# The last passes of an attention pipeline in an order of their own, with half of a later product among them, and GpSimd's gathers in another order

## The diff under test

- GpSimd: two of its last low parts of the first experts' weights move behind a first gather each; the early gathers of tiles 0 and 1 have another order; in the loop, `residual_rows(t)` stands ahead of `gather(t + 3)` where it stood behind `gather(t + 4)`; the splits of the second experts' first weights start one pass earlier.
- SyncE: in passes up to 5 the queries, keys and values are stored ahead of the loading of attention results, not behind it.
- TensorE in pass 1: keys and values are projected ahead of the turning of tile 0's queries and keys.
- All engines: the passes from 7 on are written out stage by stage in an order of their own. `gate_up(0, 0)` stands among them, and waits for the low parts of four tiles alone. The projected rows of tiles 4 to 7 go to another PSUM bank.

```diff
@@ -442,6 +442,10 @@
         FIRST = 0
+        def projected_rows(t):
+            return psum[:, 4 if t < TILES - 4 else 3, D:2 * D]
         def among(t):
@@ -594,19 +598,29 @@
                                  ctx_flat[t, im, :].rearrange("(q f) -> q f", f=D)).then_inc(cx1_loaded[t % 2], 16)
-            for t in range(TILES + 2):
+            for t in range(TILES - 1):
                 if among(t - 1):
                     load_queries_and_keys(t - 1)
-                    if among(t + 1):
-                        load_values(t - 1)
+                    load_values(t - 1)
                 if among(t - 2):
                     move_results(t - 2)
-                if among(t - 1) and not among(t + 1):
-                    load_values(t - 1)
+                if t < TILES - 2:
+                    store_qkv(t)
                 if among(t - 2):
                     load_results(t - 2)
-                if among(t):
+                if t == TILES - 2:
                     store_qkv(t)
+            load_queries_and_keys(TILES - 2)
+            load_values(TILES - 2)
+            store_qkv(TILES - 1)
+            move_results(TILES - 3)
+            load_queries_and_keys(TILES - 1)
+            load_results(TILES - 3)
+            move_results(TILES - 2)
+            load_values(TILES - 1)
+            load_results(TILES - 2)
+            move_results(TILES - 1)
+            load_results(TILES - 1)
             def next_w1(e, u):
@@ -999,10 +1013,22 @@
                                         ).then_inc(cx1_ready, 1)
+            def scaled_moments(t):
+                steps.wait()
+                moments_of(stats_z, moments_z, var_z)
+                scale_residual(t)
+            def stream_moments(t):
+                finish_stream(t)
+                steps.wait()
+                row_stats(H[:, t, :], stats_h)
+                steps.wait()
+                moments_of(stats_h, moments_h, var_h)
             def add_residual(t):
                 ve.wait_ge(residual_ready, t + 1)
-                nc.vector.tensor_tensor(Z[t % 2][:], psum[:, 4, D:2 * D], residual[t % 3][:], ALU.add).then_inc(z_ready, 1)
+                nc.vector.tensor_tensor(Z[t % 2][:], projected_rows(t), residual[t % 3][:], ALU.add).then_inc(z_ready, 1)
             def scale_residual(t):
@@ -1023,20 +1049,18 @@
                                         ).then_inc(n3_ready, 1)
-            for t in range(-1, TILES + 4):
+            for t in range(-1, TILES - 1):
                 if among(t):
                     final_rows(t - 4)
-                if among(t + 1):
-                    combine(t + 1, range(TOP0 - 1, -1, -1))
-                    ve.wait_ge(combined, t + 2)
-                    row_stats(H[:, t + 1, :], stats_n)
+                combine(t + 1, range(TOP0 - 1, -1, -1))
+                ve.wait_ge(combined, t + 2)
+                row_stats(H[:, t + 1, :], stats_n)
                 if among(t - 2):
                     scale_heads(t - 2)
-                if among(t + 1):
-                    steps.wait()
-                    moments_of(stats_n, moments_n, var_n)
+                steps.wait()
+                moments_of(stats_n, moments_n, var_n)
                 if among(t - 3):
@@ -1058,6 +1082,35 @@
                     shift_scores(t - 1)
+            def residual_stats(t):
+                add_residual(t)
+                ve.wait_ge(z_ready, t + 1)
+                row_stats(Z[t % 2][:], stats_z)
+                scaled_moments(t)
+            new_rows(TILES - 1)
+            final_rows(TILES - 5)
+            residual_stats(TILES - 4)
+            add_qkv_bias(TILES - 1)
+            scale_heads(TILES - 3)
+            key_pairs(TILES - 2)
+            stream_moments(TILES - 4)
+            largest_scores1(TILES - 2)
+            shift_scores(TILES - 2)
+            final_rows(TILES - 4)
+            scale_heads(TILES - 2)
+            key_pairs(TILES - 1)
+            largest_scores1(TILES - 1)
+            shift_scores(TILES - 1)
+            residual_stats(TILES - 3)
+            stream_moments(TILES - 3)
+            scale_heads(TILES - 1)
+            final_rows(TILES - 3)
+            for t in range(TILES - 2, TILES):
+                residual_stats(t)
+                stream_moments(t)
+                final_rows(t)
             ve.wait_ge(sig_ready, 1)
@@ -1338,8 +1391,7 @@
                     load_table(ACT.Sqrt)
-                if among(t + 1):
-                    root_of(t + 1, var_n, moments_n, dev_n, root_n)
+                root_of(t + 1, var_n, moments_n, dev_n, root_n)
                 if among(t - 1):
@@ -1347,6 +1399,46 @@
                     load_table(ACT.Exp)
+            def root_z_of(t):
+                root_of(t, var_z, moments_z, dev_z, root_z)
+            def root_h_of(t):
+                root_of(t, var_h, moments_h, dev_h, root_h)
+            def final_copies(t):
+                copy_final_rows(t)
+                high_final_rows(t)
+            exponentials1(TILES - 3)
+            copy_results(TILES - 4)
+            copy_rows(TILES - 1)
+            copy_probs1(TILES - 3)
+            load_table(ACT.Sqrt)
+            root_z_of(TILES - 4)
+            copy_queries(TILES - 2)
+            root_h_of(TILES - 4)
+            load_table(ACT.Exp)
+            exponentials1(TILES - 2)
+            copy_probs1(TILES - 2)
+            final_copies(TILES - 5)
+            copy_queries(TILES - 1)
+            copy_results(TILES - 3)
+            exponentials1(TILES - 1)
+            load_table(ACT.Sqrt)
+            copy_probs1(TILES - 1)
+            root_z_of(TILES - 3)
+            copy_results(TILES - 2)
+            root_h_of(TILES - 3)
+            final_copies(TILES - 4)
+            root_z_of(TILES - 2)
+            final_copies(TILES - 3)
+            root_h_of(TILES - 2)
+            copy_results(TILES - 1)
+            final_copies(TILES - 2)
+            root_z_of(TILES - 1)
+            root_h_of(TILES - 1)
+            final_copies(TILES - 1)
             act.wait_ge(logits_copied, TILES)
@@ -1409,7 +1501,7 @@
                 scatter(t)
-            with pool.Fori(0, E0 // 2 - 1) as i:
+            with pool.Fori(0, E0 // 2 - 2) as i:
                 for u in range(2):
@@ -1470,29 +1562,28 @@
             pool.wait_ge(weights_ready, 1)
-            for k in (7, 6, 5, 4, 3):
-                gather_early(0, k)
-            for k in (2, 1, 0):
-                gather_early(1, k + 5)
-                gather_early(0, k)
-            for k in reversed(range(5)):
-                gather_early(1, k)
+            for u in range(2):
+                gather_early(u, TOP0 - 1)
+                low_weights(E0 - 2 + u, u)
+            for t, k in ((0, 6), (0, 5), (0, 4), (1, 6), (0, 3), (1, 5), (1, 4), (0, 2), (0, 1), (0, 0),
+                         (1, 3), (1, 2), (1, 1), (1, 0)):
+                gather_early(t, k)
             for k in reversed(range(TOP0)):
             pool.wait_ge(late_loaded, 16 * len(late))
-            for t in range(-1, TILES + 4):
-                if among(t + 4) and t + 4 > 2:
-                    gather(t + 4)
+            for t in range(TILES + 4):
                 if among(t):
                     residual_rows(t)
+                if among(t + 3):
+                    gather(t + 3)
                 if among(t - 4):
                     ins.then_inc(pool_setup, 1)
-                if among(t - TILES) and t < TILES + 2:
-                    split_weights(t - TILES, 0, t - TILES, False)
+                if TILES - 1 <= t <= TILES:
+                    split_weights(t - TILES + 1, 0, t - TILES + 1, False)
             with pool.Fori(0, (E1 - 2) // 2) as i:
@@ -1737,6 +1828,8 @@
                 pe.wait_ge(qk_loaded[t % 2], 64 * (t // 2 + 1))
+                if t >= TILES - 2:
+                    pe.wait_ge(z_ready, TILES - 3)
                 for n in range(2):
@@ -1748,10 +1841,10 @@
                     pe.wait_ge(cx1_ready, t)
-                if t >= 2:
+                if 2 <= t < TILES - 2:
                     pe.wait_ge(z_ready, t - 1)
                 if t >= 3:
-                    pe.wait_ge(logits_copied, t - 2)
+                    pe.wait_ge(logits_copied, t - 2 if t < TILES - 2 else t - 3)
                 for g in range(KD):
@@ -1787,10 +1880,12 @@
                     pe.wait_ge(z_ready, t)
-                product(psum[:, 4, D:2 * D], [(CXT1[t % 2][:, g, :], wo1[:, g, :]) for g in range(KD)]).then_inc(projected1, 1)
+                product(projected_rows(t), [(CXT1[t % 2][:, g, :], wo1[:, g, :]) for g in range(KD)]).then_inc(projected1, 1)
             def turn_final_rows(t):
                 pe.wait_ge(n3_ready, t + 1)
+                if t > 0:
+                    pe.wait_ge(logits_copied, t)
                 for f in range(KD):
@@ -1802,42 +1897,6 @@
                         ).then_inc(logits_ready, 1)
-            for t in range(TILES + 4):
-                if among(t):
-                    turn_rows1(t)
-                if among(t - 2):
```

(96 more changed lines are left out.)

## The program it belongs to

```python
h = tok(x)
h = h + attn0(layernorm(h))
h = h + experts0(layernorm(h))                # top 8 of 32, capacity 256
# second attention
n = layernorm(h); Q, K, V = n @ wq + bq, n @ wk + bk, n @ wv + bv
Q, K, V = (a.reshape(B * 16, S, 16) for a in (Q, K, V))   # a plain reshape mixes tokens and heads
ctx = softmax(Q @ K.T / 4) @ V
out = ctx.reshape(B, S, E) @ wo + bo + n
h = h + layernorm(out) * gamma + beta
# second experts
n = layernorm(h); s = sigmoid(n @ router_w.T)
comb = top2_weights(s + corr)                 # best group of 2, then best 2 experts
h = h + sum_e comb[:, e] * down_e(silu(n @ gate_e) * (n @ up_e)) + shared(n)
```

## Baseline

| what | before |
|---|---|
| time, median of 3 runs | 532.71 us (530.52 to 534.66) |
| the profiled execution's own time | 530.3 us |
| its span in the trace | 528.5 us |
| busy: PE, DVE, ACT, POOL | 413.6, 361.5, 252.2, 242.9 us |
| busy of PE in 280 to 300, 300 to 320, 320 to 340, 340 to 360 us | 6.42, 7.85, 8.52, 13.79 us of 20 |
| busy of POOL in the same stretches | 15.11, 15.42, 16.29, 16.05 us of 20 |
| granted TensorE clock in the same stretches | 0.57, 0.63, 0.67, 0.76 |
| chain that ended last, by engine | PE 43%, DVE 27%, issue 11%, DMA 7%, POOL 5% |

### One profiled run, no edit

The page is one execution under the profiler, slowest core; times in us unless marked ns, Lnnn a source line. Parts: engine busy times, 40 slices in busy tenths (PEclk is TensorE's granted clock), DMA queues, the critical chain, the costliest instruction groups (busy, mean ns, idle before and its releaser), DMA issues.

```text
span 528.5 us, 10042 instructions
## 1 busy us (share of the span) xinstructions
PE 413.6 (78%) x3336; PEld 363.9 (69%) x3336; DVE 361.5 (68%) x854; ACT 252.2 (48%) x488; POOL 242.9 (46%) x243
## 2 busy tenths in 40 slices
PE   5889989896767999999991642658776567999993
PEld 4678878674357999999990422536665453899992
DVE  4667777864669999999995453666885534665543
ACT  1155555544426888888871111433555542422230
POOL 0102666656653545454567778887111320134420
PEclk9999999988778999999996655787888878799998
DMA  8997111111164999999965367466554522053201
GB/s 280 406 403 273 59 57 56 62 55 63 61 210 166 308 323 313 308 320 316 313 212 191 106 104 130 110 121 100 76 75 66 75 26 71 0 160 95 111 0 61
DMA packets 102268, 82.48 MB, mean 156 GB/s; under 512 B 69434, under 2 KB 74970, under 8 KB 102106
## 3 DMA queue, kind: packets, MB, share of 16 engines
q1 hardware_dynamic: 96090, 69.18, 44.7%
q0 software_dynamic: 6144, 12.87, 8.2%
HBM read 55.99 MB, written 29.94 MB: 163 GB/s over the span
## 4 chain that ended last, share of the span: by engine, by line
PE 43%; DVE 27%; issue 11%; DMA 7%; POOL 5%; ACT 4%; SPq 2%; DVEq 1%; POOLq 0%; ACTq 0%
PE psum L1505 30%; PE psum L1857 4%; POOL spare L1419 4%; DVE y_rows L873 3%; DVE N_low L878 3%; PE psum L1766 2%; DVE work L865 2%; DVE hid_high L885 2%; DMA ctx_flat<-CX 2%; DVE dn_low L891 1%; PE psum L1553 1%; PE psum L1612 1%; DVE hid_low L884 1%; DMA qkv_flat<-work 1%; POOL room L1419 1%
## 5 line engine op out<-in xcount | busy, mean ns | idle before, releaser
L1505 PE MATMUL psum<-N_high,w_high 128*128 128x256 f32 (+1 forms) x264 | 83.4, 316 | 3.4 <-DVE N_low L878 3.3
L1393 POOL DMA_INDIRECT expert_rows<-row,slots x64 | 63.0, 984 | 47.1 <-issue 26.7
L1400 POOL TENSOR_TENSOR w_low<-gu_w,w_high 128x768 fp32r<-128x768 f32 x30 | 55.5, 1850 | 61.7 <-ACT w_high L1216 61.7
L1505 PE MATMUL psum<-N_low,w_high 128*128 128x256 f32 (+1 forms) x264 | 80.5, 305 | 0.0
L1505 PE MATMUL psum<-N_high,w_low 128*128 128x256 f32 (+1 forms) x264 | 80.1, 303 | 0.0
L1419 POOL DMA_INDIRECT spare<-expert_results,used_slots x48 | 50.0, 1041 | 15.2 <-issue 13.3
L1505 PEld LDWEIGHTS psum<-N_high,w_high 128*128 128x128 f32 x264 | 51.7, 196 | 4.3 <-issue 4.3
L1505 PEld LDWEIGHTS psum<-N_low,w_high 128*128 128x128 f32 x264 | 51.6, 196 | 0.0
L1505 PEld LDWEIGHTS psum<-N_high,w_low 128*128 128x128 f32 x264 | 51.6, 195 | 0.0
L1174 ACT ACT_TABLE_LOAD x36 | 46.2, 1283 | 9.5 <-DMA tok_b<-in_tok_b 8.8
L1725 PE MATMUL psum<-const,N 128*128 128x128 f32 x16 | 4.5, 372 | 44.0 <-DVE N L961 44.0
(11 more groups left out here) (223 smaller groups left out, 1102.7 us busy)
## 6 DMA issues: line engine op xcount, KB each, us to landing
gu_w<-in_gu_w SPq DMA_DIRECT2D x32, 384.0 KB, 4.2
expert_rows<-zeros SPq DMA_DIRECT2D x2, 4096.0 KB, 23.2
dn_w<-in_dn_w SPq DMA_DIRECT2D x32, 256.0 KB, 3.4
xrows<-expert_rows SPq DMA_DIRECT2D x32, 256.0 KB, 3.9
expert_results<-y_rows SPq DMA_DIRECT2D x32, 256.0 KB, 3.6
gu_w<-in_w SPq DMA_DIRECT2D x9, 384.0 KB, 3.6
qkv_flat<-work SPq DMA_DIRECT2D x8, 384.0 KB, 3.0
room<-comb_flat SPq DMA_DIRECT2D x3, 784.0 KB, 4.6
```

Source lines behind the costliest of these rows:

```text
L1393: pool.indirect_dma_start(table, bass.IndirectOffsetOnAxis(ap=slots[:, t, k:k + 1], axis=0), row[t % 2][:], None, bounds_check=E0 * ROWS - ...
L1400: nc.gpsimd.tensor_tensor(gu_low[u][:], gu_w[u][:].rearrange("p k n -> p (k n)"), gu_high[u][:].bitcast(F32), ALU.subtract).then_inc(gu_lo ...
L1505: mm = nc.tensor.matmul(dst, a, b, start=(n == 0), stop=(n == len(terms) - 1))
```

## Forecast, written ahead of the run

The prediction took a chain of waits among VectorE, TensorE and ScalarE as the bound, with GpSimd's gathers setting the pace ahead of it. Gains of 12 + 3 + 4 + 1.5 = 20.5 us gave 512 us, range 503 to 521.

## Measured

New time over old: 0.9677, so faster.

| what | before | after |
|---|---|---|
| time, median of 4 runs each | 533.68 us (530.52 to 536.33) | 516.34 us (513.75 to 518.78) |
| ratio, 95% interval | | 0.9677 (0.9598 to 0.9755) |
| the profiled execution's own time, span | 530.3 us, 528.5 us | 514.84 us, 513.0 us |
| busy PE, DVE, POOL in 300 to 320 us, of 20 | 7.85, 8.64, 15.42 us | 11.34, 10.71, 16.42 us |
| chain that ended last: PE, DVE, POOL | 43%, 27%, 5% | 50%, 24%, 1% |

The account below looks back on a forecast made before the run.

Parts of the forecast that it names:

- 12 us at tile 2's rows: Start of pass 2, second attention: VectorE's 8.88 us wait for GpSimd's residual goes, the pass before comes some 3 us sooner.
- 3 us in the passes from there to tile 7's rows: Three passes of about 15.2 us come near 13.8 through the earlier store of queries, keys and values; 3 us counted.
- 4 us in the tail: Tile 7's rows to first gate and up product, 50.25 us: closing gaps, bias about 7 us after rows, saves 4 us.
- 1.5 us from the half product taken out of the end: End of the pipeline: moving the half product saves 1.5 us, as VectorE's choice of experts then sets the pace.
- The strongest way to the other side: GpSimd waits for VectorE's residual additions, late gathers stall five passes by 4 us each, tail loses: 538 us; slower: chance 0.02.

## Looking back

### Why the prediction was right, and which steps missed

The forecast was 512 us, 503 to 521; the kernel takes 516.34 us against 533.68, ratio 0.9677 (0.9598 to 0.9755). The main cause of the gain, and its largest single part, is that GpSimd adds a tile's residual before it issues the next tiles' gathers, so that VectorE no longer idles 8.88 us for it: that order alone takes the kernel before from 532.32 to 524.31 us, and undoing it alone in the changed kernel gives 522.38 us. By these two it is worth 8.0 or 6.0 us of the 17.3, and not all of them. With the other new orders up to pass 6 (GpSimd's early gathers, SyncE's earlier store, TensorE's order in pass 1) it is 518.08 us; with the last passes written out too, but the first half of the gate and up product still behind them, 512.56 us. Moving that half product ahead of the last tiles' work gives some of this back by the medians, 516.34 us; the intervals of the two overlap (0.9628, 0.9596 to 0.9661 without the move), and it is the traces that show a loss. The forecast was a sum of four terms; the profiled executions hold them as follows (12.2 + 1.2 + 3.2 - 1.1 = 15.5 us). Each term is read from one execution before and one after: in three kernels that are alike up to tile 7's rows, the passes from tile 2's rows to there took 71.88, 71.68 and 73.99 us, so that a difference of 2 us there is within the scatter.

- **12 us at tile 2's rows, made of the wait of 8.88 us and 3 us of earlier gathers: the size was right, the second part wrong, and so the size in part by luck.** Tile 2's rows came 12.22 us sooner (314.74 for 326.96 us). But tile 2's last gather starts at 302.83 us and before at 303.06: two gathers did move into the gaps of the weight splits, and GpSimd then waited 1.08 and 1.46 us for the last expert results to be stored. By the traces, what brought the other 3 us is TensorE's order in pass 1, which the forecast left out: keys and values are projected before queries and keys return from DRAM, so tile 1's bias is added at 311.31 us where it was 315.00. The rows of TensorE and VectorE before, then of TensorE after the change:

```profile
310.43 1.12 PE L1742 MATMUL psum<-const,work 128*128 128x128 f32 x4 [6.30 <-DMA work<-qkv_flat]
311.34 3.62 PE L1505 MATMUL psum<-wqkv,NT 128*128 128x256 f32 x8
315.00 0.96 DVE L969 TENSOR_TENSOR work<-psum,bqkv 128x768 f32<-128x768 f32 x1 [2.85 <-PE psum L1505]
```

```profile
301.32 4.49 PE L1596 MATMUL psum<-wqkv,NT 128*128 128x256 f32 x12 [0.46 <-ACT NT L1346]
...
308.68 0.66 PE L1835 MATMUL psum<-const,work 128*128 128x128 f32 x4 [2.88 <-DMA work<-qkv_flat]
```

  No run moved this order alone. With GpSimd's loop order alone, and TensorE's as before, the bias stayed at 315.19 us; with everything changed but GpSimd's loop order it came at 310.93 us.
- **3 us in the passes from there to tile 7's rows: 1.24 us.** The step that failed is that the two passes ahead of tile 7's rows keep the 13.8 us that they took before. The first three came to it (41.43 us for 45.59), a gain of 4.16 us. Then one pass took 16.34 us for 13.77. One VectorE instruction with two inputs in SBUF took 3.02 us there, all of it on the chain that ended last, and 0.68 us a pass later; it ended at 368.16 us, and four casts of zeros on GpSimd beside it at 367.86. The timeline of both engines in the changed kernel:

```profile
365.14 3.02 DVE L1036 SCALAR_TENSOR_TENSOR Z<-Z,moments_z,gamma 128x256 f32<-128x256 f32 x1
...
365.59 1.16 POOL L1583 CAST hid_high<-zeros 128x512 fp32r<-128x512 f32 x2
366.70 1.16 POOL L1583 CAST hid_low<-zeros 128x512 fp32r<-128x512 f32 x2
```

  With the half product moved back the same casts end at 366.92 us, the instruction starts at 367.16, and it takes 0.76 us. With 15 products of constants put into an idle time of TensorE near the end, and the order up to here unchanged, it starts beside them again, takes 1.83 us and ends at 365.66 us, the casts at 365.36. So that the casts held it fits three traces; but in the kernel before it ran beside the same casts from 367.20 us and took 0.81 us, and no run moved the casts alone. What decides between 0.81 and 3.02 us stays open. The Trainium skill, GPSIMD Engine Reference, section Specifications, says that GpSimd shares its SBUF interfaces with VectorE, with contention for VectorE instructions that have two SBUF inputs. The 3.02 us agree with such contention; the 0.81 us show that it need not cost this much.
- **4 us in the tail: 3.16 us.** From tile 7's rows to the choice of experts 47.77 us pass for 50.93. Tile 7's bias came 7.12 us behind its rows, as the forecast wanted (about 7), for 10.72 before. In the kernel with the other early orders but the old last passes the stretch takes 52.77 us (386.99 to 439.76), so that the new order of the last passes is what shortens it. The last trip through DRAM and the normalization behind it still follow one upon the other.
- **1.5 us from the half product taken out of the end: a loss of 1.1 us.** The forecast saw that VectorE's choice of experts sets the pace there. The step that failed is that TensorE's idle time, which the moved product leaves there, costs nothing. From the start of the choice to the first addition of an expert's result 12.18 us pass for 11.60, and from there to the end 66.43 for 65.89. TensorE idled 3.59 us, and the granted clock was 0.50 and 0.53 in the two stretches behind it (439 to 442 and 442 to 446 us), the lower of its two levels (1.2 and 2.4 GHz). With the half product moved back it idled 1.26 us, the clock was 1.00, the stretch took 9.93 us and the kernel 512.56 us. With the 15 products of constants put into the gap the clock was 1.00 too, and the stretch took 9.42 us. The Trainium skill, TensorE: Matmul & The Clock Gate, section What's actually happening, has it that "the default state is throttled, and activity releases the throttle"; the two runs agree.

The strongest way to the other side, that GpSimd would wait for VectorE and its gathers would come late in every pass, happened only in small part: GpSimd doesn't wait for VectorE, but the gathered rows of tiles 3 and 4 do come late, and VectorE waits 2.40 and 1.22 us for them. Behind that it doesn't: the gathers of tile 7 are issued up to 364.92 us, and VectorE adds them up from 373.36 us.

Open stay what SyncE's order, a tile's queries, keys and values stored ahead of the loading of attention results, is worth to the whole (undone alone it gave 517.85 us, in the scatter of the changed kernel's 513.75 to 518.78 us, though the three passes from tile 2's to tile 5's rows took 47.35 us and not 41.43), and how much of the difference between passes, 13.2 to 16.3 us, is the clock's.

### What to carry to other kernels

On an engine that both issues transfers and does small element work for others, put the small result that somebody waits for ahead of the block of issues, once the data allow it; look for it in the wait that names that engine although its other work is far ahead of its consumers. The block then comes later, so see that it isn't waited for in its turn: here 2.40 and 1.22 us were. Work that is moved into an earlier gap leaves a gap where it stood: if another engine sets the pace there, nothing is won, and TensorE may come out of the gap at half its clock. Run the parts of a change apart: here the whole was faster, and by the traces one part of it lost time. Sum a chain's terms only as far as the next engine that can take over, and check the gain at several points of the trace: it stood at 12.2, 16.4 and 13.5 us at tiles 2, 5 and 7.

### What the runs showed of the hardware

An idle time of TensorE of 3.59 us was followed by a granted clock of 0.50 and 0.53 in the 3 and 4 us behind it; with products in the same place and 1.08 or 1.26 us of idle time behind them, the clock stayed at 1.00. One VectorE instruction with two inputs in SBUF, of 256 elements a partition, took 3.02 us beside four GpSimd casts, and 1.83 us beside them in another kernel, for 0.68 to 0.90 us in the passes behind; in the kernel before it took 0.81 us beside the same casts. With the half product moved back, two instructions with one input in PSUM took 0.42 and 0.55 us beside the casts, as elsewhere; with the gathers put back ahead of the residual, an instruction with one tensor in SBUF (`TENSOR_SCALAR`, 256 elements a partition) took 1.60 us beside them, for 0.41. And whole passes of one execution took 13.2 to 16.3 us; runs of the changed kernel differ by up to 5.0 us.
